# Attention plus FP4 feed-forward on one Trainium2 core: where the softmax division is done

## The chip, the cores and the metric
The kernel runs on one core of one Trainium2 chip. The metric is the device time of one execution in microseconds (us); lower is better. Before the change it is 2002.34 us, the median of three runs (1999.88 to 2002.65).

## The reference, cut to what matters
The input is 4 batch rows of 1024 tokens by 512 features. A layer norm, an attention layer and a residual come first, then a layer norm, a feed-forward layer with 4-bit weights (1408 inner features) and a residual. Only the attention matters here. Its weights are a softmax, so each row of exponentials is divided by its sum:

```python
q, k, v = (to_heads(q), to_heads(k), to_heads(v))   # 8 heads of 64
scores = jnp.einsum('bdsh,bdth->bdst', q, k) / SCALE
weights = jax.nn.softmax(scores, axis=-1)
feats = jnp.einsum('bdst,bdth->bdsh', weights, v)
```

## The kernel before, in words
The program has three blocks in sequence: a preparation (unpacking of the weights, to about 125 us), the attention (to about 1355 us) and the feed-forward (to the end). Everything is float32; the score product takes k as a high and a low part.

The attention goes through the 4 batch rows one after the other, the first three by a hardware loop, the last by its own copy of the code. A batch row is 64 **units**: 4 pairs of heads, by 8 tiles of 128 query tokens, by the 2 heads of the pair. A unit is one tile of probabilities, 128 query rows by 1024 keys. Each engine runs its own list of instructions in order, tied to the others by semaphores. One pass g of the loop (a **step**, 66 in a row, as `LAG` is 2) does this:

- TensorE (`scores`, `project`, `transposes`): the scores of unit g, 4 matmuls of 512 columns (L897); then the filler of the step, if it has one; then the 8 transposes of unit g-2 (L920), 4 into each half of a PSUM tile.
- VectorE: the negated row maximum of unit g from PSUM (L805); then its part of the filler; then the copy of the upper half of the transposed unit g-2 out of PSUM (L754, `copy_transposed`); then, after a q or k filler in the step before, the rounding casts of `high_parts` (L701), and in some steps statistics and normalisation of the next row's input (L669 to L689).
- ScalarE: the exponential of unit g with its row sum as accumulated output (L644); its part of the filler; the copy of the lower half of unit g-2 (L608). In a step without filler this copy stands ahead of the exponential; in a step with filler it stands behind the filler.
- GpSimd: the low parts of q and k (L534), behind VectorE's casts: two instructions for a q filler, four for a k filler.

The scores have two PSUM tiles, so the scores of unit g wait for the exponential of unit g-2. The transposes of unit g wait for its exponential and, half by half, for the copies of unit g-1.

The **fillers** are written out in `attention_schedule`. Of each pair's 16 steps, 4 hold a value product `pv` (steps 7, 11, 15, ... of the row, each for the 4 units whose transposes are done: 32 recorded matmuls of 256 columns, L869) and 4 a projection of q or k for the next pair (the last pair of the last row has none). A row also has 6 value projections in steps 0 to 5, and in the first three rows 8 transposes of normalised input `xt`, in steps 43, 45, 46, 47, 49, 50, 51 and 52. After the units comes a tail with the output projection `wo`; `pv` of the last 4 units stands in it.

Where the division is done: VectorE takes the reciprocals of 4 units' sums at once (`sums`, `recip`, L760) and spreads them to 64 columns each (`recip_wide`, L762). Behind the matmuls of `pv`, TensorE transposes that (L874) so that the reciprocals lie along the free dimension, ScalarE copies them out (`recip_cols`, L601), and VectorE multiplies them into the product on its way to `featsT` (L714). In a step with `pv`, VectorE and ScalarE both wait at that place for the end of the product.

## Time and profile before

| | |
|---|---|
| runs | 1999.88, 2002.34, 2002.65 us |
| profiled execution, from its first to its last instruction | 2000.2 us |
| TensorE matmuls | 1774.7 us busy, 89% |
| VectorE | 1390.7 us busy, 70% |
| ScalarE | 1071.4 us busy, 54% |
| GpSimd | 891.5 us busy, 45% |
| mean granted TensorE clock | 0.973 of full speed |

The times are of whole executions; the profile is of a single one, for which the page gives the span alone. A busy share says how much of the span an engine worked, not whether the others waited for it. In a row of a timeline the first number is the start in us from the start of the span, the second the duration; a bracket holds the engine's idle time before it and what ended it.

### The profile page before, as it was taken

The numbers are of one execution on the slowest core, as the hardware profiler recorded it, in microseconds if no ns is written. First come the engines' busy times: TensorE is split into PE (matmuls) and PEld (weight loads), VectorE is DVE, ScalarE is ACT, GpSimd is POOL, SyncE is SP. The second block draws the span as 40 slices with busy tenths as digits, with TensorE's granted clock in tenths as the row PEclk, the third lists the DMA queues.
The fourth block names the chain that finished last, engine by engine and source line by source line (L and its number), as shares of the span: only waits on it lengthen the run. The fifth ranks groups of instructions, "written<-read, shape, count | busy, mean of one in ns | idle before, by whom it ended". The sixth has DMA issues, their size and how long they took to land. (4 is left out here: it accounts for less than half of the span.)

```text
span 2000.2 us, 28408 instructions
## 1 busy us (share of the span) xinstructions
PE 1774.7 (89%) x8902; PEld 1197.6 (60%) x8902; DVE 1390.7 (70%) x2048; ACT 1071.4 (54%) x1850; POOL 891.5 (45%) x663
## 2 busy tenths in 40 slices
PE   0269999899999899999999999996999999999995
PEld 0145666654666664666665566763776666666663
DVE  8944666554666654566655466663889989999996
ACT  3422455532455542355552355552787787777784
POOL 5721323031223132123214032302889889888986
PEclk9679999999999999999999999997999999999998
DMA  2250000014000105000004000007412012112101
GB/s 64 79 210 6 19 19 12 22 51 136 17 17 6 33 11 170 16 17 12 32 1 147 22 1 1 1 21 240 177 43 85 31 58 79 42 47 79 42 10 53
DMA packets 74285, 106.41 MB, mean 53 GB/s; under 512 B 7474, under 2 KB 40762, under 8 KB 73274
## 3 DMA queue, kind: packets, MB, share of 16 engines
q1 hardware_dynamic: 74170, 104.95, 15.4%
q8 instruction: 64, 1.05, 0.2%
q14 instruction: 51, 0.42, 0.1%
HBM read 62.72 MB, written 42.21 MB: 52 GB/s over the span
## 5 line engine op out<-in xcount | busy, mean ns | idle before, releaser
L644 ACT ACTIVATE probs<-score_psum,neg_max 128x1024 f32<-128x1024 f32 x256 | 285.4, 1115 | 354.3 <-DVE neg_max L805 342.0
L1340 PE MATMUL ffn_psum<-x_parts,w 128*128 (+1 forms) x1408 | 361.8, 402 | 35.5 <-DMA x_parts<-x_parts_scratch 15.2
L805 DVE TENSOR_REDUCE neg_max<-score_psum 128x1 f32<-128x1024 f32 x256 | 312.4, 1220 | 34.4 <-PE score_psum L897 31.6
L1340 PEld LDWEIGHTS ffn_psum<-x_parts,w 128*128 128x128 f32 x1408 | 258.7, 189 | 125.0 <-DVE part L1281 25.5
L534 POOL TENSOR_TENSOR q_parts<-qk_full,q_parts 64x512 fp32r<-64x512 f32 x64 | 81.5, 1273 | 552.7 <-DVE q_parts L701 550.2
L1161 POOL TENSOR_TENSOR gate_up_sum<-part 128x512 f32<-128x512 f32 x176 | 269.6, 1533 | 94.8 <-DVE part L1281 94.0
L754 DVE COPY probsT<-transpose_psum 128x512 f32<-128x512 f32 x256 | 175.5, 685 | 182.0 <-PE transpose_psum L920 181.0
L920 PE MATMUL transpose_psum<-ident,probs 128*128 128x128 f32 x2048 | 267.4, 273 | 21.4 <-ACT probsT L608 19.5
L1281 DVE SCALAR_TENSOR_TENSOR part<-ffn_psum,consts,part 128x512 f32<-128x512 f32 x352 | 248.0, 741 | 54.0 <-PE ffn_psum L1340 28.3
L920 PEld LDWEIGHTS transpose_psum<-ident,probs 128*128 128x128 f32 x2048 | 234.9, 140 | 80.4 <-issue 56.9
L534 POOL TENSOR_TENSOR k_low<-qk_full,k_high 64x512 fp32r<-64x512 f32 x128 | 162.9, 1273 | 230.9 <-DVE k_high L701 223.4
L1172 POOL TENSOR_TENSOR yT<-yT,down_part 128x512 f32<-128x512 f32 x160 | 238.4, 1509 | 6.4 <-ACT down_part L1213 6.4
L869 PE MATMUL general_psum<-probsT,v 128*64 128x256 f32 x2048 | 235.1, 382 | 4.7 <-ACT xnT L588 4.7
L897 PE MATMUL score_psum<-k_high,q_parts 128*128 128x512 f32 x512 | 227.0, 443 | 11.2 <-POOL k_low L534 10.2
L1196 ACT ACTIVATE part<-ffn_psum,consts 128x512 f32<-128x512 f32 x352 | 217.9, 703 | 18.8 <-PE ffn_psum L1340 18.7
L608 ACT ACTIVATE probsT<-transpose_psum 128x512 f32<-128x512 f32 x256 | 152.6, 596 | 105.5 <-PE transpose_psum L920 103.9
L897 PE MATMUL score_psum<-k_low,q_parts 128*128 128x512 f32 x512 | 203.1, 397 | 5.6 <-issue 5.6
L869 PEld LDWEIGHTS general_psum<-probsT,v 128*64 128x64 f32 x2048 | 141.3, 137 | 92.7 <-issue 22.5
L1348 PE MATMUL ffn_psum<-h_high,w 128*128 128x512 f32 x352 | 149.7, 425 | 15.7 <-DVE h_low L1254 12.4
L1348 PE MATMUL ffn_psum<-h_low,w 128*128 128x512 f32 x352 | 140.2, 398 | 0.0
L714 DVE TENSOR_TENSOR featsT<-general_psum,recip_cols 128x256 f32<-128x256 f32 x64 | 27.2, 425 | 143.2 <-ACT recip_cols L601 143.2
L859 PE MATMUL general_psum<-wv,xnT 128*128 128x512 f32 x256 | 118.0, 605 | 0.0
(95 smaller groups left out, 2401.0 us busy)
## 6 DMA issues: line engine op xcount, KB each, us to landing
x_parts_scratch<-probs SPq DMA_DIRECT2D x64, 256.0 KB, 2.7
x_parts<-x_parts_scratch SPq DMA_DIRECT2D x7, 2048.0 KB, 7.8
x_in<-in_L_attn_x_dram SPq DMA_DIRECT2D x48, 256.0 KB, 2.6
ffn_values<-stage SPq DMA_DIRECT2D x33, 256.0 KB, 2.7
w<-ffn_values SPq DMA_DIRECT2D x11, 768.0 KB, 15.0
residual<-in_L_attn_x_dram SPq DMA_DIRECT2D x32, 256.0 KB, 2.6
x_scratch<-x_out SPq DMA_DIRECT2D x32, 256.0 KB, 2.1
residual<-x_scratch SPq DMA_DIRECT2D x8, 1024.0 KB, 5.2
```

The source lines that it names most:

```text
L534: nc.gpsimd.tensor_tensor(low[rows, h, tok], qk_full[own, n % 2, :], parts[own, h, tok].bitcast(f32), ALU.subtract).then_inc(low_ready, 1)
L644: nc.scalar.activation(probs[:, g % PROBS, :], score_psum[:, g % 2, :], ACT.Exp, bias=neg_max[:, g % PROBS, :], accum_out=sums[:, g // PV_ ...
L805: nc.vector.tensor_reduce(neg_max[:, g % PROBS, :], score_psum[:, g % 2, :], AX.X, ALU.max, negate=True).then_inc(max_ready, 1)
L869: nc.tensor.matmul(out_bank[h * HD:(h + 1) * HD, 0:PV_TOKENS], v[:, t, p * P + h * HD:p * P + (h + 1) * HD], probsT[:, c % 2, t, h, :], st ...
L897: last = nc.tensor.matmul(score_psum[:, g % 2, n * NC:(n + 1) * NC], q_parts[s][:, h, st * P:(st + 1) * P], k_part[s][:, h, n * NC:(n + 1) ...
L920: last = nc.tensor.transpose(transpose_psum[:, n, k * P:(k + 1) * P], probs[:, g % PROBS, t * P:(t + 1) * P], ident[:])
L1161: nc.gpsimd.tensor_tensor(gate_up_sum[:, s, which, :], part[:, s, 2 * which, :], part[:, s, 2 * which + 1, :], ALU.add).then_inc((gate_sum ...
L1172: nc.gpsimd.tensor_tensor(yT[:, j, :], yT[:, j, :], down_slot(i, j), ALU.add).then_inc(y_added, 1)
L1196: nc.scalar.activation(part[:, s, n // 2, :], psum[:, bank, :], ACT.Copy, scale=group_scale(use)).then_inc(emptied[bank], 1)
L1281: nc.vector.scalar_tensor_tensor(part[:, s, n // 2, :], psum[:, bank, :], group_scale(use), part[:, s, n // 2, :], ALU.mult, ALU.add).then ...
L1340: last = nc.tensor.matmul(psum[:, bank, :], w[:, i, which * KT + k, :], x_part(ph.chunk_of(use), part, k), start=part == 0, stop=part == 1)
L1348: last = nc.tensor.matmul(psum[:, bank, :], w[:, i, 2 * KT + j, :], moving[:, i % SLOTS, :], start=moving is h_high, stop=moving is h_low)
```

## The change
The probabilities of each unit are divided by their sums in place, in SBUF, before they are transposed. VectorE gets a new step `normalise_probs`, between its maximum (and its filler) and its copy of transposed probabilities: in step g it takes the reciprocal of unit g-1's sums, 128x1, and multiplies the unit's 128x1024 probabilities by it. TensorE's transposes of a unit wait for that instead of for the exponential. The reciprocals for 4 units, their spreading, their transposition behind `pv`, their copy by ScalarE and VectorE's multiplication are gone; ScalarE copies the product itself, 128x256, from PSUM to `featsT`. In the diff the first `copy_out` is the one of ScalarE, the second that of VectorE.

```diff
             def copy_out(use, b=None, split=None):
                 if kind == "pv":
                     c = use[1]
                     act.wait_ge(general_done, done(use, b))
-                    nc.scalar.activation(recip_cols[:, c % 2, :], general_psum[:, bank, PV_TOKENS:],
-                                         ACT.Copy).then_inc(cols_ready, 1)
+                    p, tok = place(c)
+                    nc.scalar.activation(featsT[:, p, tok], general_psum[:, bank, 0:PV_TOKENS],
+                                         ACT.Copy).then_inc(emptied[bank], 1)
...
-                                             accum_out=sums[:, g // PV_UNITS % 2, g % PV_UNITS:g % PV_UNITS + 1],
+                                             accum_out=sums[:, g % PROBS:g % PROBS + 1],
...
             def copy_out(use, b=None):
-                if kind == "pv":
-                    c = use[1]
-                    p, tok = place(c)
-                    dve.wait_ge(cols_ready, b * PV_CHUNKS + (c + 1))
-                    nc.vector.tensor_tensor(featsT[:, p, tok], general_psum[:, bank, 0:PV_TOKENS],
-                                            recip_cols[:, c % 2, :], ALU.mult).then_inc(emptied[bank], 1)
...
-                if g % PV_UNITS == PV_UNITS - 1:
-
-                    dve.wait_ge(exp_done, b * UNITS + (2 + g + 1))
-                    nc.vector.reciprocal(recip[:, c % 2, :], sums[:, c % 2, :]).then_inc(recip_step, 1)
-                    dve.wait_ge(recip_step, b * PV_CHUNKS + (c + 1))
-                    nc.vector.tensor_copy(recip_wide[:, c % 2], recip[:, c % 2, :].rearrange(
-                        "p (u o) -> p u o", o=1).to_broadcast([P, PV_UNITS, HD])).then_inc(recip_ready, 1)
+
+            def normalise_probs(g, b):
+                s = g % PROBS
+                dve.wait_ge(exp_done, b * UNITS + (2 + g + 1))
+                nc.vector.reciprocal(recip[:, s:s + 1], sums[:, s:s + 1]).then_inc(recip_ready, 1)
+                dve.wait_ge(recip_ready, b * UNITS + (g + 1))
+                nc.vector.tensor_scalar(probs[:, s, :], probs[:, s, :], recip[:, s:s + 1], None, ALU.mult
+                                        ).then_inc(probs_ready, 1)
...
+                    if 1 <= g <= UNITS:
+                        normalise_probs(g - 1, b)
                     if g >= LAG:
                         copy_transposed(g - LAG, b)
...
-                    pe.wait_ge(recip_ready, b * PV_CHUNKS + (c + 1))
-                    for m in range(PV_UNITS // 2):
-                        last = nc.tensor.transpose(out_bank[:, PV_TOKENS + m * P:PV_TOKENS + (m + 1) * P],
-                                                   recip_wide[:, c % 2, 2 * m:2 * m + 2, :].rearrange(
-                                                       "p u d -> p (u d)"), ident[:])
...
             def transposes(g, b):
-                pe.wait_ge(exp_done, b * UNITS + (2 + g + 1))
+                pe.wait_ge(probs_ready, b * UNITS + (g + 1))
```

## Rows read from the trace of the kernel before

**Rows 1.** Busy time by engine, attention block: stretch, then engines, clock, DMA

```profile
163.00:1340.00 1177.00, 1138.11 (x6313) 745.59 (x6312) 706.42 (x1131) 551.81 (x963) 286.29 (x260) 1.00 0.11 33
```

**Rows 2.** TensorE's waits, 175 to 1340 us: total, times, longest

```profile
PE transpose_psum L920 <- ACT probsT L608: 19.5, 23, 1.6
...
PE score_psum L897 <- POOL k_low L534: 6.1, 8, 0.8
```

**Rows 3.** Groups of instructions: busy us, mean ns, idle before

```profile
L874 PE MATMUL general_psum<-ident,recip_wide 128*128 128x128 f32 x128 | 28.0, 300 | 0.0
...
L601 ACT ACTIVATE recip_cols<-general_psum 128x256 f32<-128x256 f32 x64 | 24.3, 380 | 44.7 <-PE general_psum L874 44.7
```

**Rows 4.** Timeline, last batch row: three steps without filler, one with pv

```profile
1291.61 0.48 PE L897 MATMUL score_psum<-k_high,q_parts 128*128 128x512 f32 x1
...
1292.82 1.23 DVE L805 TENSOR_REDUCE neg_max<-score_psum 128x1 f32<-128x1024 f32 x1 [0.25 <-PE score_psum L897]
...
1293.41 0.48 PE L897 MATMUL score_psum<-k_high,q_parts 128*128 128x512 f32 x1
...
1293.96 0.68 DVE L754 COPY probsT<-transpose_psum 128x512 f32<-128x512 f32 x1
...
1294.42 1.03 PE L920 MATMUL transpose_psum<-ident,probs 128*128 128x128 f32 x8
1294.62 1.23 DVE L805 TENSOR_REDUCE neg_max<-score_psum 128x1 f32<-128x1024 f32 x1
...
1295.34 0.50 PE L897 MATMUL score_psum<-k_high,q_parts 128*128 128x512 f32 x1
...
1296.36 0.17 DVE L760 RECIPROCAL recip<-sums 128x4 f32<-128x4 f32 x1
...
1296.56 0.30 DVE L762 COPY recip_wide<-recip 128x256 f32<-128x256 f32 x1
...
1297.16 0.48 PE L897 MATMUL score_psum<-k_high,q_parts 128*128 128x512 f32 x1
...
1301.87 0.44 PE L874 MATMUL general_psum<-ident,recip_wide 128*128 128x128 f32 x2
1302.15 1.04 PE L920 MATMUL transpose_psum<-ident,probs 128*128 128x128 f32 x8
...
1302.94 0.48 PE L897 MATMUL score_psum<-k_high,q_parts 128*128 128x512 f32 x1
```

**Rows 5.** Two VectorE lines, SBUF to SBUF: ns shortest/median/longest

```profile
L298 DVE TENSOR_SCALAR grid<-mag x16: 678/698/2701, 10.5 to 94.4; 128x1024 int32<-128x1024 int32 x8, 128x1088 int32<-128x1088 int32 x8
...
L689 DVE TENSOR_SCALAR xn<-x_in,rstd,shift x24: 529/540/1596, 337.8 to 1001.7; 128x512 f32<-128x512 f32 x24
```

**Rows 6.** Groups of VectorE by shape, both read PSUM

```profile
L754 DVE COPY probsT<-transpose_psum 128x512 f32<-128x512 f32 x256 | 175.5, 685 | 182.0 <-PE transpose_psum L920 181.0
...
L1304 DVE TENSOR_SCALAR yT<-ffn_psum,consts 128x512 f32<-128x512 f32 x16 | 11.9, 749 | 5.8 <-PE ffn_psum L1348 5.8
```

**Rows 7.** Timeline of GpSimd, two sets of four k_low instructions

```profile
331.78 5.31 POOL L534 TENSOR_TENSOR k_low<-qk_full,k_high 64x512 fp32r<-64x512 f32 x4 [8.61 <-DVE k_high L701]
341.79 5.34 POOL L534 TENSOR_TENSOR k_low<-qk_full,k_high 64x512 fp32r<-64x512 f32 x4 [4.70 <-DVE k_high L701]
```

**Rows 8.** Timeline of VectorE, inside the second set

```profile
345.90 1.52 DVE L689 TENSOR_SCALAR xn<-x_in,rstd,shift 128x512 f32<-128x512 f32 x1
```

**Rows 9.** Timeline, second batch row, steps 19 (pv) and 20

```profile
562.78 1.22 DVE L805 TENSOR_REDUCE neg_max<-score_psum 128x1 f32<-128x1024 f32 x1
564.11 1.11 ACT L644 ACTIVATE probs<-score_psum,neg_max 128x1024 f32<-128x1024 f32 x1 [2.35 <-DVE neg_max L805]
...
565.48 0.60 ACT L608 ACTIVATE probsT<-transpose_psum 128x512 f32<-128x512 f32 x1
...
566.51 1.03 PE L920 MATMUL transpose_psum<-ident,probs 128*128 128x128 f32 x8
```

**Rows 10.** Timeline of TensorE, first row's step 64, behind its last unit

```profile
425.85 1.13 PE L920 MATMUL transpose_psum<-ident,probs 128*128 128x128 f32 x8 [0.54 <-ACT probsT L608]
```

More of the change, by code:

```diff
@@ L369, in build_attention @@
         neg_max = sb("neg_max", [P, PROBS, 1])
-        sums = sb("sums", [P, 2, PV_UNITS])
-        recip = sb("recip", [P, 2, PV_UNITS])
-        recip_wide = sb("recip_wide", [P, 2, PV_UNITS, HD])
+        sums = sb("sums", [P, PROBS])
+        recip = sb("recip", [P, PROBS])
         probs = sb("probs", [P, PROBS, SEQ])
         probsT = sb("probsT", [P, 2, ST, 2, PV_TOKENS])
-        recip_cols = sb("recip_cols", [P, 2, PV_TOKENS])
         residual = sb("residual", [P, 2, F])
@@ L421, in build_attention @@
         copied_high = sem("copied_high")
-        recip_step = sem("recip_step")
         recip_ready = sem("recip_ready")
-        cols_ready = sem("cols_ready")
+        probs_ready = sem("probs_ready")
         general_done = sem("general_done")
@@ L868, in project @@
                         for h in range(2):
-                            nc.tensor.matmul(out_bank[h * HD:(h + 1) * HD, 0:PV_TOKENS],
+                            last = nc.tensor.matmul(out_bank[h * HD:(h + 1) * HD, 0:PV_TOKENS],
                                              v[:, t, p * P + h * HD:p * P + (h + 1) * HD],
                                              probsT[:, c % 2, t, h, :], start=t == 0, stop=t == ST - 1)
-                    pe.wait_ge(recip_ready, b * PV_CHUNKS + (c + 1))
-                    for m in range(PV_UNITS // 2):
-                        last = nc.tensor.transpose(out_bank[:, PV_TOKENS + m * P:PV_TOKENS + (m + 1) * P],
-                                                   recip_wide[:, c % 2, 2 * m:2 * m + 2, :].rearrange(
-                                                       "p u d -> p (u d)"), ident[:])
                 elif kind == "wo":
```

## The prediction
> **What bounds the kernel now.** The change touches only the attention block, so the busy times of that stretch come first [rows 1]: TensorE is busy 1138.1 of 1177 us at the full granted clock (1.00, the 2.4 GHz level), VectorE 706.4, ScalarE 551.8, GpSimd 286.3. TensorE's waits come next [rows 2]: the largest is 19.5 us in 23 pieces, for ScalarE's copies of transposed probabilities; 6.1 us in 8 pieces go to k_low. So TensorE sets the pace, and what is taken from it counts in full, unless another engine is then late. The busy shares can't tell that. A timeline of one period can, and the cleanest is in the last row, where three steps without filler (short ones, below) and one with pv alternate [rows 4]. Scores start at 1291.61, 1293.41, 1295.34, 1297.16 and again at 1302.94: steps of 1.80, 1.93, 1.82 and 5.78 us, 11.33 together. In a short step TensorE needs only 1.80 us, and VectorE's maximum and copy take 1.14 and 0.66 from start to start (1292.82 to 1293.96 to 1294.62), also 1.80. So a short step has no room on VectorE, though the engine is idle in 40% of the block.
>
> **What is removed.** From TensorE the 128 transposes of the spread reciprocals. Their busy time is 28.0 us [rows 3], but the two in a pv step start 0.28 us before the next transposes [rows 4], and the tail of a matmul overlaps what follows: 64 x 0.27 = 17.3 us. ScalarE swaps one 128x256 copy of 380 ns for another of that shape from the same bank [rows 3]: nothing. VectorE loses 0.17 + 0.30 us in one step of four [rows 4] and its multiplication in the pv step, where it sat waiting. These count where VectorE is late, and nothing else.
>
> **What is added.** 256 reciprocals of one column, 0.20 us each until the next instruction (1296.36 to 1296.56, four columns there [rows 4]), and 256 multiplications of 128x1024 by a column of scalars, from SBUF to SBUF, which this trace doesn't have. From below: the same operation on 1024 integers with constants has a shortest run of 0.678 us [rows 5]. From above: 128x512 with two columns of scalars takes 0.540 [rows 5]; 512 more elements at the rate the 1024-element run allows (at most 0.27 us) make 0.81. One column of scalars against a plain copy costs 749 - 685 = 0.064 us [rows 6], so I take 0.68 + 0.065 = 0.75, nearest to the lower row. If the operation ran at the rate of the maximum, it would be the 1.23 us of that row [rows 4]; the far bound, unlikely, as both rows 5 show about twice that rate. The Trainium skill says the same ("VectorE: DVE Perf Modes", the perf-mode tier table): `tensor_scalar` on fp32 in SBUF is doubled, on PSUM not; by its 1227 ns for 2048 elements half the elements would be some 0.7 us, an estimate that would take about 1 us off the sum. With overlap of neighbours (0.09, the 0.30 us instruction frees VectorE after 0.21) VectorE's short step grows by 0.20 + 0.66 = 0.86 to 2.66 us. Over the block it adds about 235 us and takes out 57, so VectorE is at some 885 of 1177 us, 75%: not the bound on average.
>
> **The wait it adds.** Transposes of unit g now wait for the multiplication, which VectorE issues in step g+1, behind the maximum of unit g+1; behind it queue the copy of unit g-1, the casts, and the next maximum, for which the exponential and so the scores two steps on wait. Take the period of the last row with its first scores at 0 [rows 4]. Maximum at 1.21; reciprocal at 2.35, multiplication 2.55 to 3.30; copy at 3.21; next maximum at 3.87; its multiplication 5.21 to 5.96; maximum 6.53. TensorE wants the first affected transposes 1.01 us after its scores (1294.42 less 1293.41), at 2.81. With 0.2 us from release to matmul (an estimate, the same as the handoff from 1296.36 to 1296.56 between two VectorE instructions) they start at 3.50. That puts the third scores at 4.29; their transposes want 5.30 and get 6.16; the pv step starts at 6.95 instead of 5.55. So +1.40 us, with -0.27 in the pv step, where all is early again. There are 5 such periods in the last row (steps 44 to 63): **+7.0 us**.
>
> Elsewhere fillers mostly cover it: pv adds 3.96 us to a step (5.78 less 1.82 [rows 4]), and the q, k and v fillers, of 8 recorded matmuls of 512 columns, about as much. What stays, by the same steps:
> - Two adjacent short steps (25, 26) in each row: 3.50 against 2.81, less the 0.13 us that the second short step loses today (1.93 against 1.80 [rows 4]): 0.56 x 4 = **+2.2**.
> - Pair starts 16 and 32, where TensorE already waits for k_low [rows 2]. There the -0.27 of the pv step before is not realised: 0.27 x 8 = **+2.2**. The casts that start k_low come about 0.5 us earlier ahead of step 16 (VectorE no longer waits in a pv step) and 0.5 later ahead of 32: no net.
> - A late maximum reaches TensorE through ScalarE. Today the maximum of step 19 starts at 562.78 [rows 9], exponential at 564.11, copy at 565.48, which ends 0.4 us before the transposes at 566.51. With 0.86 us more ahead of it the copy ends at 566.94 and the transposes start some 0.15 later, at 567.1, while TensorE without its reciprocals would be there at 566.24: 0.86 us. That pattern (casts ahead of a pv step, a short step behind) comes at 20 and 60 in three rows: 6 x 0.86 = **+5.2**. Where a short step with casts is followed by a q or k filler (40 and 41, 56 and 57), the maximum comes 0.9 to 1.5 us later than today, ScalarE's exponential, filler and copy behind it, and the next transposes, by the same count, 0.9 and 0.7 us: 4 x 0.9 + 3 x 0.7 = **+5.7**.
> - Steps 44 to 51 in three rows, with xt fillers of four transposes: TensorE waits for ScalarE's chain there today, which hides most of it. 0.5 us stays at 44 to 46 and 0.6 at 50, where the maximum is later by 0.86 us less the 0.3 us copy: 3 x 1.1 = **+3.3**.
> - The end of a row: step 64 already waits [rows 10]; there unit 63's multiplication runs behind the copy of unit 61 and, in three rows, behind a GpSimd set (below), 1.3 us of the 1.6: 3 x 1.6 + 0.2 = **+5.0**.
>
> Sum: 7.0 + 2.2 + 2.2 + 5.2 + 5.7 + 3.3 + 5.0 = 30.6; less 17.3 = +13.3 us. Against the profiled execution's 2000.2 us this is 2013.5. The median of the runs lies 2.1 above that span, so **2016 us**, 0.7% slower.
>
> **Port shared with GpSimd.** A VectorE instruction of this kind that meets GpSimd waits: the normalisation at 345.90 took 1.52 us instead of 0.54 [rows 5, 8], inside a set of four GpSimd instructions. GpSimd hardly suffered: 5.34 us with it, 5.31 without [rows 7]. GpSimd is busy 286.3 of 1177 us, 24%, so about 62 of 256 multiplications meet it and wait half an instruction on average (5.31 / 4 / 2 = 0.66 [rows 7]), some 40 us of VectorE time. I put this only into the row ends and xt steps above; a quarter of it exposed would be 10 us more, in the range. The Trainium skill speaks against the change more strongly ("SBUF — State Buffer", who interferes with whom): a doubled VectorE instruction and a GpSimd one exclude each other, and the later "fully blocks". For VectorE's side the trace agrees, with 1.52 us; for GpSimd's side the rows show 0.03 us.
>
> **Rivals.**
> (a) GpSimd is held up too. Two multiplications fall into each k_low set ahead of a pair start; if each holds it 0.75 us, 8 starts come 1.5 us later, 12 us, and with it some exposed waits of VectorE (8 us): 2035. For: TensorE already waits there. Against: rows 7. By the page's rule in the paragraph before, this is how it would go.
> (b) The saving wins, faster. TensorE loses 17.3 us of work, and if the lateness of 0.69 us in a short step doesn't arise (a multiplication of no more than 0.06 us, or transposes whose weights and first matmuls are held up less than I think), the stalls vanish: 2002.3 - 17.3 = 1985, or about 1992 with some left. It decides where the exposed stalls fall under 17.3 us. For: VectorE is 40% idle and no longer waits for pv. Against: rows 4, where copy and maximum fill a short step.
> (c) Stalls and saving cancel within 4 us: 2002. That needs stalls of only 17 of the 30.6 us, the last-row term and about half of the others.
> (d) The multiplication runs undoubled, 1.23 us: each of some 30 exposed places costs about 0.5 to 0.9 us more, about 20 us in all: 2036.
>
> **How the numbers follow.** Chances: my sum 0.62, (a) 0.14, (b) 0.10, (c) 0.08, (d) 0.06. No change means within 0.2% (4 us), about what a measurement of this kernel can tell. Slower is the sum, (a) and (d) less 0.01 for the lowest sums: 0.81; same 0.09; faster 0.10. The sum's own range: stalls from 20 us (multiplication 0.68, row ends 0.4 each) to 45 (0.81 and 10 us of port waits), 2005 to 2030. The range asked for reaches from (c) to above (a) and (d): 2000 to 2040, which leaves (b) and stray cases out.
>
> **What would show it.** Right: 256 multiplications near 0.75 us, some near 1.5 to 2 beside GpSimd; TensorE waiting for `probs` from the multiplication in short steps, 0.7 to 0.9 us each; a period in the last row near 12.5 us instead of 11.33; a pv step of 5.5; the attention block 13 us longer; the feed-forward as long as before. Wrong: a period of 11.1 (then (b)), sets of k_low near 7 us (then (a)), a multiplication of 1.2 us (then (d)), or a lower granted clock in the attention.

## The result

The kernel after takes **2019.49 us**, the median of 4 runs (2017.79 to 2022.78), beside 2001.64 us of the kernel before (4 runs, 1999.88 to 2002.65): a ratio of 1.0092, 95% interval 1.0078 to 1.0107. It is slower, by 17.9 us; the forecast was 2016, with a range of 2000 to 2040. Its profiled execution is the slowest of its four: 2022.78 us, a span of 2021.0. Against the span of before, 2000.2, that is 20.8 us more, so about 3 us in the readings below belong to that one execution.

### The profile page after: what moved, and what is told of

Same layout as the page of the kernel before. It is cut to its first block and busy times, and to the rows that moved or that the text cites. A ratio compares the mean times of both kernels' runs of the same rounds, so it can differ in the third digit from the quotient of the medians.

```text
span 2021.0 us, 28403 instructions
## 1 busy us (share of the span) xinstructions
PE 1771.5 (88%) x8774; PEld 1182.6 (59%) x8774; DVE 1580.5 (78%) x2368; ACT 1072.0 (53%) x1850; POOL 910.1 (45%) x663
## 5 line engine op out<-in xcount | busy, mean ns | idle before, releaser
L1330 PEld LDWEIGHTS ffn_psum<-x_parts,w 128*128 128x128 f32 x1408 | 257.8, 189 | 124.1 <-DVE part L1271 25.5
L910 PE MATMUL transpose_psum<-ident,probs 128*128 128x128 f32 x2048 | 275.2, 276 | 40.2 <-ACT probsT L606 30.6
L910 PEld LDWEIGHTS transpose_psum<-ident,probs 128*128 128x128 f32 x2048 | 229.6, 141 | 134.4 <-issue 102.5
L531 POOL TENSOR_TENSOR k_low<-qk_full,k_high 64x512 fp32r<-64x512 f32 x128 | 182.0, 1422 | 226.1 <-DVE k_high L699 218.6
L864 PE MATMUL general_psum<-probsT,v 128*64 128x256 f32 x2048 | 240.2, 388 | 6.0 <-ACT xnT L585 5.9
L755 DVE TENSOR_SCALAR probs<-probs,recip 128x1024 f32<-128x1024 f32 x256 | 229.1, 895 | 9.1
L1186 ACT ACTIVATE part<-ffn_psum,consts 128x512 f32<-128x512 f32 x352 | 218.1, 704 | 17.6 <-PE ffn_psum L1330 17.6
L1338 PE MATMUL ffn_psum<-h_high,w 128*128 128x512 f32 x352 | 149.0, 423 | 15.7 <-DVE h_low L1244 11.4
```

The costliest lines, as they stand in the source:

```text
L531: nc.gpsimd.tensor_tensor(low[rows, h, tok], qk_full[own, n % 2, :], parts[own, h, tok].bitcast(f32), ALU.subtract).then_inc(low_ready, 1)
L864: last = nc.tensor.matmul(out_bank[h * HD:(h + 1) * HD, 0:PV_TOKENS], v[:, t, p * P + h * HD:p * P + (h + 1) * HD], probsT[:, c % 2, t, h, ...
L910: last = nc.tensor.transpose(transpose_psum[:, n, k * P:(k + 1) * P], probs[:, g % PROBS, t * P:(t + 1) * P], ident[:])
L1186: nc.scalar.activation(part[:, s, n // 2, :], psum[:, bank, :], ACT.Copy, scale=group_scale(use)).then_inc(emptied[bank], 1)
L1330: last = nc.tensor.matmul(psum[:, bank, :], w[:, i, which * KT + k, :], x_part(ph.chunk_of(use), part, k), start=part == 0, stop=part == 1)
L1338: last = nc.tensor.matmul(psum[:, bank, :], w[:, i, 2 * KT + j, :], moving[:, i % SLOTS, :], start=moving is h_high, stop=moving is h_low)
```

## The profile after

Busy time of each engine over the whole span (the page), then in the stretch of the attention that [rows 1] shows (columns as there).

```profile
PE 1771.5 (88%) x8774; PEld 1182.6 (59%) x8774; DVE 1580.5 (78%) x2368; ACT 1072.0 (53%) x1850; POOL 910.1 (45%) x663
```

```profile
163.00:1340.00 1177.00, 1114.58 (x6038) 716.93 (x6036) 878.93 (x1426) 538.15 (x940) 305.20 (x260) 0.99 0.11 33
```

VectorE has gone from 706.4 to 878.9 us in the stretch and is still idle in a quarter of it; TensorE, which has less to do, has fallen from 1138.1 to 1114.6 and waits more. The shares don't say on whom. The waits of TensorE, from 175 to 1360 us as the block now ends some 20 us later, and the groups of the two instructions in dispute say more:

```profile
PE transpose_psum L910 <- ACT probsT L606: 29.9, 31, 1.9
PE transpose_psum L910 <- DVE probs L755: 9.6, 22, 0.9
PE score_psum L887 <- ACT probs L642: 8.0, 6, 1.4
...
PE score_psum L887 <- POOL k_low L531: 3.4, 2, 1.7
```

```profile
L531 POOL TENSOR_TENSOR k_low<-qk_full,k_high 64x512 fp32r<-64x512 f32 x128 | 182.0, 1422 | 226.1 <-DVE k_high L699 218.6
L755 DVE TENSOR_SCALAR probs<-probs,recip 128x1024 f32<-128x1024 f32 x256 | 229.1, 895 | 9.1
```

The transposes' wait for ScalarE's copy has risen from the 19.5 us of [rows 2] to 29.9, and 9.6 us in 22 pieces for the new multiplication stand beside it. The last two lines are the eight pair starts (units 16 and 32 of each row): 11.4 us together, where the kernel before had 6.1. The instructions of k_low have a mean of 1422 ns, where the kernel before had 1273. One period of the last row, the same steps as in [rows 4]:

```profile
1309.80 0.48 PE L887 MATMUL score_psum<-k_high,q_parts 128*128 128x512 f32 x1
...
1311.01 1.23 DVE L798 TENSOR_REDUCE neg_max<-score_psum 128x1 f32<-128x1024 f32 x1 [0.24 <-PE score_psum L887]
...
1311.60 0.48 PE L887 MATMUL score_psum<-k_high,q_parts 128*128 128x512 f32 x1
...
1312.15 0.15 DVE L753 RECIPROCAL recip<-sums 128x1 f32<-128x1 f32 x1
...
1312.34 0.75 DVE L755 TENSOR_SCALAR probs<-probs,recip 128x1024 f32<-128x1024 f32 x1
...
1313.00 0.68 DVE L746 COPY probsT<-transpose_psum 128x512 f32<-128x512 f32 x1
1313.15 1.26 PE L910 MATMUL transpose_psum<-ident,probs 128*128 128x128 f32 x8 [0.38 <-DVE probs L755]
1313.60 1.21 DVE L798 TENSOR_REDUCE neg_max<-score_psum 128x1 f32<-128x1024 f32 x1
...
1314.16 0.48 PE L887 MATMUL score_psum<-k_high,q_parts 128*128 128x512 f32 x1
...
1315.73 1.25 PE L910 MATMUL transpose_psum<-ident,probs 128*128 128x128 f32 x8 [0.41 <-DVE probs L755]
1316.19 1.22 DVE L798 TENSOR_REDUCE neg_max<-score_psum 128x1 f32<-128x1024 f32 x1
...
1316.74 0.48 PE L887 MATMUL score_psum<-k_high,q_parts 128*128 128x512 f32 x1
...
1317.84 3.67 PE L864 MATMUL general_psum<-probsT,v 128*64 128x256 f32 x32
...
1322.30 0.48 PE L887 MATMUL score_psum<-k_high,q_parts 128*128 128x512 f32 x1
```

Follow the scores: 1.80, 2.56, 2.58 and 5.56 us, 12.50 together instead of 11.33. VectorE's maxima are 2.59 us apart (1311.01, 1313.60, 1316.19), with no idle time between its instructions: in two short steps of three it sets the pace, and TensorE waits. The pv step is 5.56 instead of 5.78. From the first scores of a row to its first `wo`, the four rows took 268.9, 271.9, 271.7 and 241.3 us before and take 273.5, 278.6, 275.1 and 250.3 now, 23.7 more together. The stretches between the rows take 42.3, 42.3 and 41.6 us (42.4, 42.5 and 41.8 before), and from the last `wo` of the attention to the end it is 627.1 before and 625.2 after: everything is inside the unit loops.

## The experiments

Each sum below starts from the medians of its own comparison; the kernel before was 2001.4 to 2002.4 us in all of them.

### The saving alone

The kernel after without the call of `normalise_probs`.

```diff
-                    if 1 <= g <= UNITS:
-                        normalise_probs(g - 1, b)
...
-                pe.wait_ge(probs_ready, b * UNITS + (g + 1))
+                pe.wait_ge(exp_done, b * UNITS + (2 + g + 1))
```

> The changed kernel without the division: no reciprocal and no multiplication, the transposes of a unit wait for its exponential as before, so the output is not normalised. It shows what the removed work is worth alone. My theory (the two reciprocal transposes of a pv step are worth 0.27 us each step, 64 times, and VectorE's freed time hardly counts): 2001.6 - 17.3 = 1984 us, 1981 to 1987, and a period in the last row of 11.33 - 0.27 = 11.06 us. Rival by busy time (28.0 us of matmul time go): 1974. Rival that nothing is saved because another engine sets the pace there: 2000 or more.

Measured: 1975.92 us (1973.75 to 1978.63), a ratio of 0.9875 (0.9859 to 0.9892). The saving is **25.5 us**, not 17.3, and the division costs 2019.5 - 1975.9 = **43.6 us**, not 30.6. Both terms of the sum were too small, and most of the two errors cancelled. 1975.92 is near the rival by busy time, 1974, but not for its reason: the next section shows the transposes alone to be worth 10.5 us, not 28. The period of the last row is 11.12 us:

```profile
1290.37 0.48 PE L885 MATMUL score_psum<-k_high,q_parts 128*128 128x512 f32 x1
...
1301.49 0.48 PE L885 MATMUL score_psum<-k_high,q_parts 128*128 128x512 f32 x1
```

### The two halves of the saving

The kernel before without the transposes of the reciprocals on TensorE:

```diff
                     pe.wait_ge(recip_ready, b * PV_CHUNKS + (c + 1))
-                    for m in range(PV_UNITS // 2):
-                        last = nc.tensor.transpose(out_bank[:, PV_TOKENS + m * P:PV_TOKENS + (m + 1) * P],
...
```

> The kernel before with its 128 transposes of spread reciprocals on TensorE left out; VectorE's reciprocal, spread and multiplication of the value product and ScalarE's copy stay (ScalarE copies what the bank held, so the quotient is not computed). It tells how the 25.5 us of the saving (2001.4 to 1975.9 without any division) fall apart. The prediction's term was 17.3 us for the transposes and nothing for the rest. Theory now: the transposes are worth 15 to 18 us, 1984 to 1987, and the other 8 to 10 us come from VectorE, which no longer sits through the pv step. Rival (the transposes carry it all, for example by their tail and the handoff behind them): 1976 to 1979. Rival (TensorE's time there was partly covered by another wait): 1990 or more.

and the kernel before without VectorE's multiplication of the product:

```diff
-                    dve.wait_ge(cols_ready, b * PV_CHUNKS + (c + 1))
-                    nc.vector.tensor_tensor(featsT[:, p, tok], general_psum[:, bank, 0:PV_TOKENS],
-                                            recip_cols[:, c % 2, :], ALU.mult).then_inc(emptied[bank], 1)
```

> The kernel before with VectorE's multiplication of the value product left out (ScalarE copies the product itself to featsT, so it is not divided); the reciprocals, their spreading and the 128 transposes on TensorE stay. The other part of the saving by itself: VectorE no longer waits in the pv step for value product, transposes and ScalarE's copy. Theory: 8 to 10 us of the saving are here, 1991 to 1994. Rival (it was idle time that cost nothing, as the prediction had it): 1999 to 2003. If this run and the one without transposes add up to the 25.5 us, the parts are independent.

Measured: 1991.57 us (1989.61 to 1992.31), 10.5 less than before, and 1994.92 us (1994.28 to 1995.84), 7.2 less. The transposes are worth less than the 15 to 18 us that were expected of them; 1991.57 lies where the rival put it that has their time partly covered by another wait. The multiplication with its wait in VectorE is a little short of the 8 to 10. The two don't add up to the 25.5 us: 7.8 are in neither. Both kernels keep VectorE's reciprocals and their spreading (0.47 us in one step of four), which the kernel without any division also lacks, so whether the 7.8 us are theirs or come of the two parts meeting isn't shown. In the last row they cost nothing: its period is 11.11 us with them and 11.12 without. Where each gains is seen from the starts of ScalarE's exponentials, one for each unit. The table holds, for the third row, the start of a unit less that of unit 0, as a difference to the same in the kernel before (us):

| unit | no transposes | no VectorE multiplication | saving alone | kernel after |
|---|---|---|---|---|
| 12 | -0.20 | -0.90 | -2.50 | -1.16 |
| 16 | -0.23 | +0.12 | -1.72 | -0.85 |
| 24 | -0.39 | -0.07 | -2.34 | -0.76 |
| 28 | -0.61 | -0.62 | -3.12 | +0.41 |
| 32 | -0.81 | +0.14 | -2.77 | +0.74 |
| 40 | -1.24 | +0.13 | -3.20 | +0.32 |
| 44 | -1.26 | -1.48 | -5.15 | +0.26 |
| 52 | -1.68 | -1.48 | -6.00 | +2.88 |
| 56 | -1.91 | -1.46 | -6.22 | +2.67 |
| 60 | -2.14 | -1.48 | -6.46 | +3.68 |
| 63 | -2.12 | -1.59 | -6.66 | +4.22 |
| 63, last row | -2.70 | +0.25 | -3.29 | +9.88 |

In this row the transposes give about 0.22 us a pv step (the period of the last row is 11.11 us, from 1273.05 to 1284.16, instead of 11.33), where the prediction had 0.27, and nothing around units 12 to 16 and 40 to 44. What VectorE's wait is worth comes in jumps: one ahead of unit 12, most of which is given back by 16, and one between 40 and 44, which stays. In the first two rows, which the table doesn't hold, 1.76 and 1.85 us of the first jump are still there at unit 16. The last row, which has no xt fillers and no statistics of a next row, keeps nothing of it. Here is the second jump, kernel before, VectorE and GpSimd:

```profile
970.36 5.34 POOL L534 TENSOR_TENSOR k_low<-qk_full,k_high 64x512 fp32r<-64x512 f32 x4 [4.70 <-DVE k_high L701]
...
973.52 0.42 DVE L714 TENSOR_TENSOR featsT<-general_psum,recip_cols 128x256 f32<-128x256 f32 x1 [2.11 <-ACT recip_cols L601]
973.87 0.68 DVE L754 COPY probsT<-transpose_psum 128x512 f32<-128x512 f32 x1
974.46 1.52 DVE L689 TENSOR_SCALAR xn<-x_in,rstd,shift 128x512 f32<-128x512 f32 x1
...
975.90 1.21 DVE L805 TENSOR_REDUCE neg_max<-score_psum 128x1 f32<-128x1024 f32 x1
```

and the same place without VectorE's multiplication:

```profile
963.77 5.41 POOL L532 TENSOR_TENSOR k_low<-qk_full,k_high 64x512 fp32r<-64x512 f32 x4 [4.45 <-DVE k_high L700]
...
966.65 0.69 DVE L747 COPY probsT<-transpose_psum 128x512 f32<-128x512 f32 x1 [1.83 <-PE transpose_psum L913]
...
967.38 0.67 DVE L688 TENSOR_SCALAR xn<-x_in,rstd,shift 128x512 f32<-128x512 f32 x1
...
967.96 1.21 DVE L798 TENSOR_REDUCE neg_max<-score_psum 128x1 f32<-128x1024 f32 x1
```

In the kernel before VectorE sits 2.11 us for ScalarE's copy of the reciprocals. Its own copy follows 3.51 us after the start of the GpSimd set, without the wait 2.88. That moves the normalisation to another point of the set, where it takes 0.67 instead of 1.52 us, and the next maximum comes 4.19 instead of 5.54 us after the set's start. So a wait of an engine that is idle 40% of the time was on the path: what stood behind it in the queue was a maximum. Of the 1.35 us between 5.54 and 4.19, 0.63 is the wait with its multiplication, and the other 0.72 comes behind it, where the normalisation takes 0.85 less: that it takes 1.52 or 0.67 us inside the same set is a matter of the moment at which it meets GpSimd. How much of the 7.2 us is such luck of timing isn't shown.

### The cost alone

The kernel before, with its division kept, and a multiplication of each unit by 1.0 in the place of the change (reciprocals of a column of ones).

```diff
+                nc.vector.reciprocal(unit_recip[:, s:s + 1], one[:]).then_inc(unit_ready, 1)
+                dve.wait_ge(unit_ready, b * UNITS + (g + 1))
+                nc.vector.tensor_scalar(probs[:, s, :], probs[:, s, :], unit_recip[:, s:s + 1], None, ALU.mult
+                                        ).then_inc(probs_ready, 1)
...
-                pe.wait_ge(exp_done, b * UNITS + (2 + g + 1))
+                pe.wait_ge(probs_ready, b * UNITS + (g + 1))
```

> The kernel before with only the added work: in the same place a reciprocal of a column of ones and an in-place multiplication of the unit's probabilities by it (by 1.0), for which the transposes wait; the old division stays, the output is right. My theory: saving and cost add up, so this is 17.9 + 17.3 = 35 us above the kernel before: 2033 to 2040, and a period in the last row of 12.5 + 0.27 = 12.8 us. Rival that the old and new work hide each other (the engines that waited for pv soak it up): nearer to 2020.

Measured: 2091.06 us (2081.47 to 2092.55), 1.0453 (1.0436 to 1.0471): 89.7 us, far beyond what was expected. The miss is the same one again, larger. VectorE's old wait in the pv step now stands ahead of a multiplication for which transposes wait:

```profile
1377.51 0.42 DVE L719 TENSOR_TENSOR featsT<-general_psum,recip_cols 128x256 f32<-128x256 f32 x1 [1.94 <-ACT recip_cols L606]
...
1377.85 0.15 DVE L773 RECIPROCAL unit_recip<-one 128x1 f32<-128x1 f32 x1
...
1378.04 0.75 DVE L775 TENSOR_SCALAR probs<-probs,unit_recip 128x1024 f32<-128x1024 f32 x1
...
1378.85 1.25 PE L937 MATMUL transpose_psum<-ident,probs 128*128 128x128 f32 x8
```

In the kernel after, the step behind pv is free of the stall (1309.80 to 1311.60, 1.80 us), and here it isn't (the next scores are at 1377.68 and 1379.86, 2.18 us). The period of the last row is 13.13 us, 1.80 more than before, where the change costs 1.38 over the kernel without division: 0.42 us a period, and over 64 of them some 27 of the 46 us that lie between 89.7 and 43.6 (an estimate).

A part of the rest is TensorE's granted clock. Its mean over the execution was 0.962 to 0.968 here and 0.972 to 0.975 in the kernel before, and the five runs go from 2081.47 us at 0.968 to 2092.55 at 0.962. Medians of 0.965 and 0.973 make at most 0.008 x 2091 = 17 us (an estimate, as if TensorE had been busy all through). In the trace the clock falls to the 1.2 GHz level at eight places inside the 64 steps of a row, each time just behind waits of TensorE of together 1.7 to 3.5 us; in the kernel before it falls at none. So this looks like a cost of the added waits too, but it is not one that the last row's period shows.

The two parts of the change are not additive: the new step is only bearable because the old wait is gone from the same queue. So 43.6 us is the cost of the division given the saving, and 89.7 us without it.

### The size of the multiplication

Two kernels after, with 16 and with 512 of the 1024 columns multiplied.

```diff
-                nc.vector.tensor_scalar(probs[:, s, :], probs[:, s, :], recip[:, s:s + 1], None, ALU.mult
+                nc.vector.tensor_scalar(probs[:, s, 0:16], probs[:, s, 0:16], recip[:, s:s + 1], None, ALU.mult
```

> The changed kernel with the multiplication cut from 1024 to 16 columns (about 0.17 us), all waits, places and instructions kept; the rest of the probabilities stays undivided. Theory of lateness (what counts is when the multiplication ends in a short step: 2.55 + 0.17 = 2.72 us against the wanted 2.81, so the transposes start at most 0.1 us late; VectorE's short step is 2.1 us instead of 2.7): near the saving alone, 1985 to 1993 us. Rival that the place and the semaphores of the new step cost, not its length: 2010 or more.

> The changed kernel with the multiplication cut to 512 columns (0.48 us), everything else kept; the other half stays undivided. Theory of lateness: in the short-step period the transposes start 0.43 and 0.6 us late instead of 0.7 and 0.9, so the stalls are about 60% of the full ones: 1984 + 0.6 x 35 = 2005 us, 2001 to 2009. If only beyond a threshold VectorE's throughput counted, it would be under 1995.

Measured: 1988.17 us (1986.57 to 1989.06) and 2001.89 (1999.96 to 2005.41), both inside what was expected. The median multiplication takes 0.234, 0.487 and 0.754 us with 16, 512 and 1024 columns. With the kernel without division the series is 1975.9, 1988.2, 2001.9, 2019.5 us, and the period in the last row 11.12, 11.47, 11.97, 12.50. The reciprocal, its wait and the shortest multiplication cost 12.3 us; then it is 54 us for each us of multiplication up to 512 columns (13.7 / 0.253) and 66 beyond (17.6 / 0.267). With half the work it would be as fast as before (ratio 1.0005, interval 0.9995 to 1.0014), so 0.75 us stands past the break-even at about 0.49.

### The multiplication in two halves

Each half has its own signal, and the four transposes of a half wait for that alone.

```diff
+                for n in range(2):
+                    half = slice(n * NC, (n + 1) * NC)
+                    nc.vector.tensor_scalar(probs[:, s, half], probs[:, s, half], recip[:, s:s + 1], None, ALU.mult
+                                            ).then_inc(probs_ready, 1)
```

> The kernel after, with its multiplication of 128x1024 in two instructions of 128x512, each with its own signal: the transposes of the low half (four of eight) can start after the first. The same work is done, VectorE issues 256 instructions more, about 0.2 us each at 0.49 to 0.50 a half. Theory (what counts is when the transposes may start): the low half is released at 0.50 instead of 0.75, 0.25 us earlier, the high half about 0.2 us later, which hides behind the four low transposes (0.6 us); but the copy and the next maximum behind it on VectorE come 0.2 us later in each short step. By the step count of the last row the two about cancel: 2012 to 2022 (2 us either side of the kernel after, or somewhat below). Rival (it is VectorE's throughput in short steps alone that counts): some 66 us per us of multiplication, as between 512 and 1024 columns, times 0.2 to 0.25: 2032 to 2036. Rival (the wait for the multiplication alone counts): 0.25 x 66 lower, 2003.

Measured: 2058.06 us (2050.51 to 2062.42), 1.029 (1.0273 to 1.0306), 38.6 above the kernel after and beyond every one of the three. The trace (an execution of 2050.51 us) shows why starting half the transposes earlier gains nothing:

```profile
1340.68 0.88 DVE L757 TENSOR_SCALAR probs<-probs,recip 128x512 f32<-128x512 f32 x2
...
1341.22 0.66 PE L912 MATMUL transpose_psum<-ident,probs 128*128 128x128 f32 x4
1341.48 0.68 DVE L746 COPY probsT<-transpose_psum 128x512 f32<-128x512 f32 x1
...
1342.31 0.63 PE L912 MATMUL transpose_psum<-ident,probs 128*128 128x128 f32 x4 [0.43 <-DVE probsT L746]
```

The low half starts 0.54 us after the multiplication's start instead of 0.81, but the high half waits for VectorE's copy of the unit before, which stands behind the second multiplication. So a short step goes at VectorE's whole time, and the period grows from 12.50 to 12.83, 1.6 us in the last five. That explains a few us. The rest lies in the steps with casts and GpSimd sets: two instructions per unit meet GpSimd instead of one, and

```profile
L757 DVE TENSOR_SCALAR probs<-probs,recip 128x512 f32<-128x512 f32 x512 | 286.9, 602 | 9.0
```

is 2 x 0.602 = 1.20 us a unit against 0.895, 0.31 us more; the undisturbed 0.486 would make 0.97. By the slope of 66 that is 20 us. The granted clock is lower too: 0.964 to 0.970 beside 0.972 to 0.974 of the kernel after, and the slower of the six runs have the lower one (2050.51 us at 0.970, 2062.42 at 0.964). Medians of 0.966 and 0.973 make at most 14 us (an estimate as above). How the 38.6 us divide between these stays open.

### GpSimd's part

Both kernels with GpSimd's low parts cut to 8 of 512 columns (the rest stays zero), so that almost no multiplication meets one.

```diff
-                        nc.gpsimd.tensor_tensor(low[rows, h, tok], qk_full[own, n % 2, :],
-                                                parts[own, h, tok].bitcast(f32), ALU.subtract
+                        few = slice(tok.start, tok.start + 8)
+                        nc.gpsimd.tensor_tensor(low[rows, h, few], qk_full[own, n % 2, 0:8],
+                                                parts[own, h, few].bitcast(f32), ALU.subtract
```

> The kernel before with GpSimd's low parts of q and k cut to 8 of 512 columns (the rest zeroed once at the start), so that GpSimd hardly works in the attention; the scores lose the low parts. Base for the next run. Expected: the 6.1 us of waits for k_low at pair starts go: about 1993 to 1998 us, if the zeroing hides in the start.

> The same cut in the changed kernel. My theory: most of the loss is TensorE waiting for VectorE in short steps, which GpSimd has no part in; the port shared with GpSimd adds a few us (k_low instructions 1.42 us instead of 1.27 on average, multiplications 0.895 instead of 0.754). So this stays 8 to 14 us above the run with the same cut in the kernel before (18 without the cut), 2003 to 2010 us. Rival (a), that meeting GpSimd is the main cost: it falls to the level of its base or below, as the saving of 17.3 us is then bare.

Measured: 1985.84 us (1985.49 to 1989.06) on the base of before and 2007.09 (2004.1 to 2011.72) on that of after. The short low parts save 16.5 us on the one (more than expected) and 12.4 on the other; the change then costs 21.3 us, against 17.9 with whole ones and 8 to 14 expected. Some of it is the clock: the base has 0.974 in three of its four runs, the other 0.968 to 0.974, and their fastest runs, both at 0.974, are 1985.49 and 2004.10 us, 18.6 apart. If meetings with GpSimd made up much of the slowdown, the difference would have shrunk well below 17.9; it did not, though the multiplication's mean fell from 0.895 to 0.771 us. So the rival that makes them the main cost falls. A few us aren't ruled out: the short low parts also take away the waits at the pair starts, and with them room in which other stalls were hidden. Meetings there are: (895 - 754) ns x 256 = 36 us of VectorE time, near the 40 us of the prediction, mostly where there is room.

### The order of the steps

Both kernels with each pv but the last two in two halves, in steps 4c+7 and 4c+9, so that no two short steps are adjacent in the last row. Where a step has an xt filler too, this now stands behind the half product and not ahead of it.

```diff
-    for c in range(UNITS // PV_UNITS - 1):
-        filler[PV_UNITS * c + PV_UNITS + LAG + 1].append(("pv", c))
+    for c in range(UNITS // PV_UNITS - 2):
+        filler[PV_UNITS * c + PV_UNITS + LAG + 3].append(("pv", c))
...
+    for c in range(UNITS // PV_UNITS - 2):
+        filler[PV_UNITS * c + PV_UNITS + LAG + 1].append(("pv_early", c))
```

> The kernel before with the value product of units c split in two halves of four key tiles: one in its old step (7, 11, ...), the other two steps later, so that the last row has no two adjacent short steps. Base for the next run. Expected: 2000 to 2003 us, since short steps lose only 0.13 us here now and then.

> The same split in the changed kernel. If the loss comes from short steps that stand next to each other (TensorE takes 1.8 us for one, VectorE 2.66), longer steps between them hide VectorE's time: in the last row the 1.40 us of each period go (7 us), and at 25 and 26 in each row 2 us; behind casts some of the stalls go as well: 2000 to 2010 us, at best 1995. If the loss came from VectorE's total load or from GpSimd, the split would change nothing: 2019.

Measured: 2065.22 us (2063.15 to 2070.23) and 2075.39 (2074.93 to 2075.89). The new order itself costs 63 us (expected were none). Its waits are elsewhere than those of before, the first of these two for ScalarE's copies of the xt fillers that were moved:

```profile
PE general_psum L878 <- ACT xnT L593: 22.6, 6, 4.5
PE score_psum L908 <- POOL k_low L539: 21.5, 8, 2.7
```

The granted clock is down as well, 0.959 to 0.963 in both (an estimate as above makes that at most 26 of the 63 us), so the comparison of the whole times, 10.2 us between the two, says little. The last row, which has no xt fillers, can be compared: 11.48 and 11.84 us a period, 0.36 apart where the ordinary order has 1.17. Adjacent short steps are what the multiplication costs there.

### VectorE's wait moved

The kernel before, with the multiplication of the product one step later, behind the next maximum, where that step has a filler.

```diff
+                        for use in filler[g - 1] if g and filler[g] else []:
+                            if use[0] == "pv":
+                                copy_out(use, b)
                         for use in filler[g]:
-                            copy_out(use, b)
+                            if use[0] != "pv" or g == UNITS - 1 or not filler[g + 1]:
+                                copy_out(use, b)
```

> The kernel before, whose only edit is on VectorE: where the step behind a pv step has a filler of its own (192 or so of the 256 steps have none or are not concerned; it holds in the rows with q, k, v or xt fillers), the multiplication of the value product is issued in that next step, behind its maximum, instead of in the pv step; otherwise it stays. VectorE then does its copy and casts of the pv step without waiting for the product. Theory (VectorE's sitting wait in the pv step costs some 8 to 10 us of the kernel before, part of what the change won back): part of that is to be had without the change's multiplications, 1993 to 1998, faster than both kernels. Rival (the bank of the product is then freed later, and the project behind it on the two banks waits): 2002 to 2010. Rival (that wait costs nothing): 2000 to 2003.

Measured: 1999.13 us (1996.74 to 2000.47, 11 runs), 0.9985 (0.9975 to 0.9994): 3 us faster than before and so the fastest of the kernels here that compute everything, but less than expected. In the third row it is 0.99 us ahead at unit 12 and level again at 16; in the first 0.98 us stay at 16. The second jump, at 44, isn't there, as step 44 has no filler and the multiplication of step 43 stays where it was. That place and the transposes the change wins and this edit doesn't.

## Why the prediction was right, and where it wasn't

**The direction and the mechanism** held. Short steps had no room on VectorE, and the transposes now wait there; the counted period gives scores at 0, 4.29 and 6.95 us behind the first, the trace 0, 4.36 and 6.94, and a period of 12.50 against 12.46. VectorE's short step is 2.59 us, predicted 2.66. Each of the 5 last periods costs 12.50 - 11.12 = 1.38 us (1.40). The single waits for the multiplication are shorter than the 0.7 to 0.9 us foretold, 0.38 and 0.41: the transposes start 0.06 us after its end (1312.34 + 0.75 to 1313.15), not 0.2. What is missing there comes in the transposes themselves, 1.26 us instead of 1.04, with VectorE's copy for their high half still running when they begin (1313.00 to 1313.68).

**The price of the multiplication**, 0.75 us from a lower row and a difference, was 0.754. The Trainium skill ("VectorE: DVE Perf Modes", perf-mode tier table) gives an estimate of some 0.7 for half of its 2048 elements; the trace agrees on the doubled rate and is a little above it.

**The term "64 x 0.27 = 17.3"** was wrong in both directions. The transposes give 0.22 where they give it, 10.5 us by themselves. What VectorE gives up, "these count where VectorE is late, and nothing else", was priced at nothing, although VectorE sat 143.2 us in 64 pieces of 1.6 to 4.2 in front of that multiplication; taking it out is worth 7.2 us alone, and with the reciprocals and their spreading 15.0 once the transposes are gone.

**The stalls**, 30.6 us, are the term that was sized wrong most: 43.6 by medians, and 47.5 in the two profiled executions (273.5 - 262.0, 278.6 - 265.1, 275.1 - 264.9 and 250.3 - 238.0, after less saving alone). The last row's share was 9.2 by the prediction and is 12.3, that of the other three 21.4 and 35.2. By the table's third row, kernel after less saving alone, with the prediction's term in brackets: up to unit 16 0.87 (0.27); 16 to 24 0.71 (0.86); 24 to 28 1.95 (0.56); 28 to 40 nothing; 40 to 44 1.89 (0.9); 44 to 52 3.47 (1.1); 52 to 60 1.26 (0.7 and 0.86); 60 to 63 0.74 and nothing behind it (1.6). So the terms that were short are the adjacent short steps 25 and 26 (in the first three rows they also carry statistics of the next one; the last row, without these, has 0.65 there), the steps around 41, and the xt steps. The late maximum at 20 and 60 was about right, the row end was too high.

**"A lower granted clock in the attention"** was named as a sign of being wrong. Over the whole stretch it is 0.99 (1.00 before), but it fell at one place of each of the first three rows. The product in step 51 waits 1.96 us for ScalarE's xnT and then takes 5.36 us instead of 3.67:

```profile
376.11 5.36 PE L864 MATMUL general_psum<-probsT,v 128*64 128x256 f32 x32 [1.96 <-ACT xnT L585]
```

```profile
376.20:381.40 5.20, 5.20 (x33) 2.91 (x33) 1.91 (x3) 2.04 (x4) 0.00 (x0) 0.67 0.00 0
```

The windows view of those 5.2 us has a granted clock of 0.67, so part of it at the 1.2 GHz level; the other two rows, at 696.98 and 1014.36, also take 5.36. Three times 1.69 is 5.1 us, more than half of what the xt steps were short of (3 x 1.1 foretold, 3.45, 4.96 and 3.47 measured), and no term had it. The 4.96 of the second row holds one more fall, behind a wait of 1.94 us for ScalarE's probsT: its scores from 675.12 on take 0.78 and 0.63 us instead of 0.48 and 0.40.

**Rival (a)** is half true. GpSimd is held up: "hardly suffered: 5.34 us with it, 5.31 without" was one meeting, and with more of them the 30 sets of four k_low take 5.65 to 6.20 us, where they took 5.31 to 5.36. The longest:

```profile
332.36 6.20 POOL L531 TENSOR_TENSOR k_low<-qk_full,k_high 64x512 fp32r<-64x512 f32 x4 [7.95 <-DVE k_high L699]
```

That is +0.9, where the rival had +1.5. The longest k_low takes 1.839 us, 0.57 over its median, less than one multiplication; the longest multiplication 1.850, 1.10 over its median, less than one k_low. By the Trainium skill ("SBUF — State Buffer", who interferes with whom) whichever of the two issues first keeps the shared ports for its whole instruction and the other waits; the trace agrees, with these two. At a pair start of the last row it shows as a wait of 1.69 us, where the kernel before had 0.81:

```profile
1187.82 0.50 PE L887 MATMUL score_psum<-k_high,q_parts 128*128 128x512 f32 x1 [1.69 <-POOL k_low L531]
```

All eight pair starts wait longer, 11.4 us in all instead of 6.1; that is 5.3, and the prediction had 2.2 and the rival 12. And the kernels with short low parts show that without it the change is no cheaper. **Rival (b)**, 1985, needed the stalls to vanish; they were larger. **Rival (c)** would nearly have held with the measured saving and the predicted stalls: 30.6 - 25.5 is 5.1, just outside its 4 us. **Rival (d)** falls with the 0.754 us.

So the forecast of +13.7 us against a measured +17.9 rests on two terms that were each a third too small: 17.3 for 25.5 and 30.6 for 43.6. The mechanism was right; that the number came so near is in part luck, as either error alone would have put it 8 or 13 us off.

## What to carry to other kernels

An engine's wait is not free because the engine is idle 40% of the time: ask what stands behind it in the queue, above all whether it is what another engine waits for (here a maximum); then removing the wait can be worth nearly as much as removing work on the busiest engine (7.2 and 10.5 us here). Price an added instruction by the steps without slack in a timeline, here 66 us for each us of an instruction issued 256 times. And don't add up the two halves of a change that share a queue: 25.5 saved and 89.7 lost gave 17.9 slower, not 64.

## What the runs showed of the hardware that was not expected

- Three of the edits lowered TensorE's mean granted clock over the whole execution: from 0.973 to 0.965 (the cost alone), 0.966 (the halves) and 0.96 (the order of the steps). Runs of one kernel differ by it too: 2081.47 us at 0.968 and 2092.55 at 0.962 are both of the cost alone.
- The granted clock fell for a product behind a wait of TensorE of 1.96 us, with other waits around it, and not in the kernel before behind one of 1.57 us. The length of that one wait doesn't decide: in the kernel with halves the same product waited 2.10 us and took 3.67.
- GpSimd's k_low, 1.273 us on average before, is 1.422 beside the multiplications: 19 us over 128 instructions. VectorE's side of the same meetings is 36 us over 256.
- The multiplication in place has 0.234, 0.487 and 0.754 us for 16, 512 and 1024 columns: 0.52 ns a column beyond about 0.22 us. Meetings with GpSimd add about the same whatever its size: its mean is 0.378 at 16 columns (+0.14), 0.633 at 512 (+0.15), 0.895 at 1024 (+0.14). Two halves pay 2 x 0.116 instead of 0.14, 1.6 times as much.
